# The first layer's q projected as three full 128-column tiles per head instead of four of 96

## The diff under test

For L0 the head's q columns are laid out as three tiles of 128: 96 columns of one of the first three query heads and 32 columns of the fourth. So q has six uses per head, three of them in the head before (the list `ahead`) and three in the head's own steps, where the third comes in step 2 before the value product. The load of q is eight transfers per head, which write that layout, and in the first head it stands after the second half of x. A q tile is copied out in two instructions, 96 rows and 32 rows. Which engine copies a bank goes by its place in the order instead of by its number, and a "pad" entry keeps the banks in turn. ScalarE now signals each piece of `oT_hi`, and VectorE takes the three small pieces first and the large one last. L1 keeps its four tiles. The diff, cut (left out: the waits that follow the new numbers, and the bookkeeping of banks):

```diff
@@ -48,21 +48,21 @@
         self.keys = sources * P
         self.scale = float(1.0 / np.sqrt(hd))
         self.score_banks = self.keys * G // 512
-        self.q_uses = G * 2
+        self.tiles = 3 if hd == 96 else G
+        self.q_uses = self.tiles * 2
         self.kv_uses = sources * 4
         self.proj = self.q_uses + self.kv_uses
         self.evacs = self.proj // 2
         self.v_groups = sources
 
 
-        self.tiles = 3 if hd == 96 else G
         self.double = sources == 1
 
-        self.q_steps = [(4, 5), (), (6, 7)] if sources == 2 else [(4,), (5,), (6, 7)]
+        self.q_steps = [(3, 4), (), (5,)] if sources == 2 else [(4,), (5,), (6, 7)]
 
 
         early = min(self.kv_uses, 6)
-        self.ahead = [("kv", u) for u in range(early)] + [("q", u) for u in range(4)]\
+        self.ahead = [("kv", u) for u in range(early)] + [("q", u) for u in range(self.tiles)]\
             + [("kv", u) for u in range(early, self.kv_uses)]
         n = len(self.ahead)
         self.ahead_steps = [self.ahead[:n // 2], self.ahead[n // 2:n * 3 // 4], self.ahead[n * 3 // 4:]]
@@ -71,13 +71,14 @@
         for b in range(NB):
             if b == 2:
                 order += [("q", u) for u in self.q_steps[2]]
+                order += [("pad", 0)] * (len(order) % 2)
             order += [("s", b)] * self.score_banks
             if b < 2:
                 order += [("q", u) for u in self.q_steps[b]]
+        own = order[:]
         order += self.ahead
-        assert len(order) % 4 == 0
-
-        own = order[:-len(self.ahead)]
+        order += [("pad", 1)] * (-len(order) % 4)
+
         if tail:
             at = own.index(("s", 5)) + self.score_banks
             own = own[:at] + tail
...
@@ -90,7 +91,11 @@
 
     def place(self, kind, u):
 
-        return self.ahead.index((kind, u)) if (kind, u) in self.ahead else len(self.ahead) + u - 4
+        return self.ahead.index((kind, u)) if (kind, u) in self.ahead else len(self.ahead) + u - self.tiles
+
+    def by_act(self, kind, u):
+
+        return self.place(kind, u) % 2 == 0
...
@@ -324,6 +332,24 @@
 
         ov_heads = ov[:, :].rearrange("p (g q) -> p g q", g=G)
 
+        def kv_place(L, u):
+
+            src, half = u // 4, u // 2 % 2
+            if u % 2:
+                at = src * TOK + half * HALF
+                return vT[0:L.hd, at:at + HALF], 1
+            dst = kT[0:L.hd, 0:NB * L.keys].rearrange("p (b s k) -> p b s k", b=NB, k=P)
+            return dst[:, 4 * half:4 * half + 4, src, :], 0
+
+        def q_parts(L, t, half):
+
+            at = slice(half * HALF, (half + 1) * HALF)
+            if L.tiles == G:
+                return [((slice(0, L.hd), t, at), slice(0, L.hd))]
+            third = L.hd // 3
+            return [((slice(0, L.hd), t, at), slice(0, L.hd)),
...
@@ -387,6 +414,16 @@
                 sp.wait_ge(lo_done, n)
                 sp.dma_start(raw, src).then_inc(loaded, 16)
 
+            def load_q(it):
+
+                tiles = q_raw[:, 0:1536].rearrange("p (k t c) -> p k t c", k=KT, c=P)
+                heads = A["l0_q"][it].rearrange("p (k c) -> p k c", k=KT)
+                third = heads[:, :, 3 * L0.hd:4 * L0.hd].rearrange("p k (t c) -> p k t c", t=3)
+                for k in range(KT):
+                    sp.dma_start(tiles[:, k, :, 0:L0.hd], heads[:, k, 0:3 * L0.hd].rearrange("p (t c) -> p t c", t=3))\
+                        .then_inc(q_loaded if k == KT - 1 else q_parts_loaded, 16)
+                    sp.dma_start(tiles[:, k, :, L0.hd:P], third[:, k, :, :]).then_inc(q_parts_loaded, 16)
...
@@ -394,13 +431,14 @@
             sp.dma_start(x[:, 0:4, :], A["x"][0:4].rearrange("b t d -> t b d")).then_inc(x_loaded[0], 16)
             sp.dma_start(ident[:, :], A["ident"]).then_inc(const_loaded, 16)
             sp.dma_start(gate_raw[:, :, :], A["gate"]).then_inc(const_loaded, 16)
-            sp.dma_start(q_raw[:, 0:1536], A["l0_q"][0]).then_inc(q_loaded, 16)
             sp.dma_start(x[:, 4:8, :], A["x"][4:8].rearrange("b t d -> t b d")).then_inc(x_loaded[1], 16)
+            load_q(0)
             sp.dma_start(o_raw[:, 0:1536], A["l0_o"][0]).then_inc(o_loaded, 16)
             sp.dma_start(bo_bc[:, :], A["bo"]).then_inc(bo_loaded, 16)
             with sp.Fori(1, L0.kv_heads) as it:
                 load(kv_raw[:, 0:768], A["l0_kv"][it], kv_loaded, kv_lo_done, it)
-                load(q_raw[:, 0:1536], A["l0_q"][it], q_loaded, q_lo_done, it)
+                sp.wait_ge(q_lo_done, it)
+                load_q(it)
                 load(o_raw[:, 0:1536], A["l0_o"][it], o_loaded, o_lo_done, it)
             load(kv_raw[:, 0:1024], A["fc1"], kv_loaded, kv_lo_done, FC1)
...
@@ -471,10 +509,11 @@
                     hi, lo = (cT_hi, cT_lo) if u // 4 == 0 else (xT_hi, xT_lo)
                     w = weights(kv_hi, kv_lo, 2 * L.hd, u % 2 * L.hd, L.hd)
                 else:
-                    half = u // G
+                    half = u // L.tiles
                     hi, lo = xT_hi, xT_lo
-                    w = weights(q_hi, q_lo, G * L.hd, u % G * L.hd, L.hd)
-                product(work[0:L.hd, L.bank[kind, u], :], list(zip(w, columns(hi, lo, half * HALF, HALF))))\
+                    w = weights(q_hi, q_lo, L.tiles * P, u % L.tiles * P, P)
+                rows = L.hd if kind == "kv" else P
+                product(work[0:rows, L.bank[kind, u], :], list(zip(w, columns(hi, lo, half * HALF, HALF))))\
                     .then_inc(S.proj_done, 1)
 
...
@@ -556,13 +595,14 @@
                         scores(L, S, it, i)
                         for u in L.q_steps[i]:
                             project(L, S, it, "q", u)
-                            if u == 4:
+                            if u == L.q_steps[0][0]:
                                 transpose_v(L, S, it, L.v_groups - 1)
                     elif i == 2:
                         transpose_p(L, S, it, 0)
-                        project(L, S, it, "q", 6)
+                        project(L, S, it, "q", L.q_steps[2][0])
                         values(L, S, it, 0)
-                        project(L, S, it, "q", 7)
+                        for u in L.q_steps[2][1:]:
+                            project(L, S, it, "q", u)
                         scores(L, S, it, 2)
                     elif i < NB:
                         if L.double:
...
@@ -849,27 +888,25 @@
...
-            def evac_projection(L, S, dst, bank, done, col, scale):
-                act.wait_ge(S.proj_done, done)
+            def evac_part(L, dst, src, col, scale):
                 if L.bias:
-                    act.activation(dst, work[0:L.hd, bank, :], ACT.Identity, bias=bias_now[:, col:col + 1],
-                                   scale=scale).then_inc(S.act_evac, 1)
-                else:
-                    act.activation(dst, work[0:L.hd, bank, :], ACT.Copy, scale=scale).then_inc(S.act_evac, 1)
+                    return act.activation(dst, src, ACT.Identity, bias=bias_now[:, col:col + 1], scale=scale)
+                return act.activation(dst, src, ACT.Copy, scale=scale)
 
             def evacuate(L, S, it, *uses):
 
                 for kind, u in uses:
-                    if u % 2 == 0:
+                    if L.by_act(kind, u):
+                        act.wait_ge(S.proj_done, L.projected(it, kind, u))
+                        bank = L.bank[kind, u]
                         if kind == "kv":
-                            src, half = u // 4, u // 2 % 2
-                            dst = kT[0:L.hd, 0:NB * L.keys].rearrange("p (b s k) -> p b s k", b=NB, k=P)
-                            dst = dst[:, 4 * half:4 * half + 4, src, :]
+                            dst, col = kv_place(L, u)
+                            evac_part(L, dst, work[0:L.hd, bank, :], G + col, 1.0).then_inc(S.act_evac, 1)
                         else:
-                            half, g = u // G, u % G
-                            dst = qT[0:L.hd, g, half * HALF:(half + 1) * HALF]
-                        evac_projection(L, S, dst, L.bank[kind, u], L.projected(it, kind, u),
-                                        G if kind == "kv" else g, 1.0 if kind == "kv" else L.scale)
+                            t = u % L.tiles
+                            for dst, rows in q_parts(L, t, u // L.tiles):
+                                done = evac_part(L, qT[dst], work[rows, bank, :], t, L.scale)
+                            done.then_inc(S.act_evac, 1)
 
             def evac_v(L, S, it, g):
                 act.wait_ge(S.vt_done, it * L.v_groups + (g + 1))
...
@@ -887,8 +924,7 @@
 
                 act.wait_ge(S.pv_done, it * NB + (b + 1))
                 for dst, src in o_parts(L):
-                    copy = act.activation(o_buf(L, 0, b)[dst], ov_heads[src], ACT.Copy)
-                copy.then_inc(S.o_hi_done, 1)
+                    act.activation(o_buf(L, 0, b)[dst], ov_heads[src], ACT.Copy).then_inc(S.o_hi_done, 1)
 
             def lin_hi(w):
...
@@ -935,9 +971,10 @@
```

(84 more changed lines are left out.)

## What the kernel has to compute

```python
G = H // KV                                    # 4 query heads for each k/v head, HD = 96
hidden = concatenate([context, latents], axis=1)   # 256 keys for each batch
q = (latents @ Wq.T);  k = (hidden @ Wk.T);  v = (hidden @ Wv.T)
scores = einsum('bkgqd,bksd->bkgqs', q, k) * scale
attn = softmax(scores)
out = einsum('bkgqs,bksd->bkgqd', attn, v)
return out @ Wo.T
...
x = x + _L0_xattn_ref(_layernorm(x), ctx_4096, ...)
x = x + _L0_ffn_ref(_layernorm(x), ...)
x = x + _L1_xattn_ref(_layernorm(x), ctx_4096, ...)
x = x + _L1_ffn_ref(_layernorm(x), ...)
```

## The kernel as it stood

| | |
|---|---|
| median of 3 runs | 1198.13 us (1197.75 to 1199.1) |
| profiled execution: its own time | 1199.13 us |
| profiled execution: span | 1197.0 us |
| TensorE matmuls (PE) busy | 1150.0 us, 96% of the span |
| VectorE (DVE) busy | 559.0 us, 47% |
| ScalarE (ACT) busy | 508.2 us, 42% |
| GpSimd (POOL) busy | 371.2 us, 31% |
| mean granted TensorE clock | 0.992 of full speed |

### One profiled run, no edit

The page is one execution under the profiler, slowest core; times in us unless marked ns, Lnnn a source line. Parts: engine busy times, 40 slices in busy tenths (PEclk is TensorE's granted clock), DMA queues, the critical chain, the costliest instruction groups (busy, mean ns, idle before and its releaser), DMA issues.

```text
span 1197.0 us, 15330 instructions
## 1 busy us (share of the span) xinstructions
PE 1150.0 (96%) x5574; PEld 913.0 (76%) x5574; DVE 559.0 (47%) x1013; ACT 508.2 (42%) x1382; POOL 371.2 (31%) x250
## 2 busy tenths in 40 slices
PE   6999999999999999996999999999999999999997
PEld 4777777777777768874788888888888888888774
DVE  5364356347247753258552533425234252433665
ACT  5464256247247624133451624526254352533530
POOL 3142034025024255455440512405033150322440
PEclk9999999999999999999999999999999999999998
DMA  7010001000000031210010100101001020100001
GB/s 257 1 41 27 1 26 39 0 26 26 0 19 1 1 117 60 88 36 1 32 57 1 53 35 35 53 0 54 34 35 53 0 88 0 38 35 1 1 16 71
DMA packets 10420, 43.55 MB, mean 36 GB/s; under 512 B 1332, under 2 KB 1588, under 8 KB 7700
## 3 DMA queue, kind: packets, MB, share of 16 engines
q1 hardware_dynamic: 10388, 43.12, 10.3%
HBM read 41.02 MB, written 2.10 MB: 36 GB/s over the span
## 4 chain that ended last, share of the span: by engine, by line
PE 85%; DVE 7%; ACT 4%; issue 2%; POOL 2%; DMA 0%; DVEq 0%; SPq 0%; ACTq 0%
PE work L444 15%; PE work L446 15%; PE work L445 15%; PE work L505 7%; PE yb L444 5%; PE yb L446 4%; PE yb L445 4%; PE pt L515 3%; PE ov L446 3%; PE ov L444 3%; PE ov L445 3%; PE pt L446 3%; PE pt L445 3%; PE pt L444 3%; ACT prob L932 1%
## 5 line engine op out<-in xcount | busy, mean ns | idle before, releaser
L1110 POOL TENSOR_TENSOR prob<-prob,exp_rcp 128x512 f32<-128x512 f32 (+1 forms) x96 | 127.3, 1326 | 626.9 <-DVE exp_rcp L1289 626.9
L444 PE MATMUL work<-xT_hi,q_hi 128*128 128x512 f32 (+1 forms) x448 | 181.5, 405 | 6.4 <-DVE xT_lo L1374 6.4
L932 ACT ACTIVATE prob<-work,neg_max 128x128 f32<-128x128 f32 (+1 forms) x384 | 149.2, 407 | 74.3 <-DVE neg_max L1312 73.0
L446 PE MATMUL work<-xT_hi,q_lo 128*128 128x512 f32 (+1 forms) x448 | 177.9, 397 | 0.0
L445 PE MATMUL work<-xT_lo,q_hi 128*128 128x512 f32 (+1 forms) x448 | 177.7, 397 | 0.0
L505 PE MATMUL work<-kT,qT 128*128 128x128 f32 (+1 forms) x768 | 128.2, 310 | 1.1 <-DVE qT L1226 0.9
L505 PEld LDWEIGHTS work<-kT,qT 128*128 128x128 f32 (+1 forms) x768 | 114.1, 191 | 14.4 <-issue 1.7
L884 ACT ACTIVATE pT_hi<-pt 128x512 fp32r<-128x512 f32 x128 | 73.8, 603 | 109.3 <-PE pt L515 109.2
L1342 DVE TENSOR_TENSOR oT_lo<-ov,oT_hi 32x128 fp32r<-32x128 f32 (+2 forms) x160 | 67.3, 421 | 102.8 <-ACT oT_hi L890 101.5
L444 PE MATMUL yb<-o_hi,oT_hi 128*128 128x512 f32 x224 | 94.0, 420 | 10.3 <-DVE oT_lo L1342 10.3
L444 PEld LDWEIGHTS work<-xT_hi,q_hi 128*128 128x128 f32 (+1 forms) x448 | 81.4, 182 | 28.3 <-DVE xT_lo L1374 6.8
(11 more groups left out here) (187 smaller groups left out, 2102.3 us busy)
## 6 DMA issues: line engine op xcount, KB each, us to landing
q_raw<-in_l_q SPq DMA_DIRECT2D x8, 1024.0 KB, 4.8
o_raw<-in_l_o SPq DMA_DIRECT2D x8, 1024.0 KB, 4.7
kv_raw<-in_l_kv SPq DMA_DIRECT2D x8, 515.0 KB, 3.3
q_raw<-in_l_q SPq DMA_DIRECT2D x4, 768.0 KB, 4.2
o_raw<-in_l_o SPq DMA_DIRECT2D x4, 768.0 KB, 4.2
qT<-in_ctxT SPq DMA_DIRECT2D x4, 512.0 KB, 7.0
x<-in_x SPq DMA_DIRECT2D x2, 1024.0 KB, 11.5
q_raw<-in_up SPq DMA_DIRECT2D x2, 1024.0 KB, 6.7
```

The lines of the kernel that those rows point to most:

```text
L444: pe.matmul(dst, l_hi, r_hi, start=first and k == 0, stop=False)
L446: mm = pe.matmul(dst, l_lo, r_hi, start=False, stop=last and k == n - 1)
L932: e = act.activation(prob[:, i % 2, g * L.keys:(g + 1) * L.keys], s[:, g, :], ACT.Exp, bias=neg_max[:, i % 2, g:g + 1], accum_out=exp_sum[ ...
L1110: pool.tensor_tensor(p, p, exp_rcp[:, b % 2, :].unsqueeze(2).broadcast_to([P, G, L.keys]), ALU.mult)\
```

## Expected

The prediction took TensorE, busy 96% of the span, to bound the kernel where the change acts. Sum: 1198.1 - 22.4 - 7 + 2 + 2 = 1172.7, say 1173 us, between 1166 and 1183.

## On the chip

New time over old: 0.9763, so faster.

| | before | after |
|---|---|---|
| median | 1198.06 us (4 runs, 1197.75 to 1199.1) | 1169.59 us (4 runs, 1169.32 to 1170.35) |
| profiled execution: its own time | 1199.13 us | 1169.32 us |
| profiled execution: span | 1197.0 us | 1167.5 us |
| mean granted TensorE clock | 0.992 | 0.993 |

The ratio is 0.9763, with a 95% interval of 0.9748 to 0.9779: 28.5 us faster. The page of the changed kernel (part 1, and the output products of part 5) says that TensorE has 96 matmuls fewer and is still the engine that is nearly always busy. Columns of the group: line, engine, operation, tiles, shapes, count, then busy us, mean ns, and idle us before it with its releaser.

A forecast was written before the change was run, and what follows sets the result against it.

The forecast's parts named there:

- 8 x 2.8 = 22.4 us: First attention, four heads: eight q projections of 2.8 us each go from TensorE, nearly all on the path.
- 7 us off: Output product: of TensorE's 9.9 us of waits for oT's low parts, 7 us go, as these end about 0.5 us sooner.
- The cost at the start of each head: Head's first steps, where TensorE loses 2.8 us of cover: about 0.5 us of new wait per head, 2 us added.
- The path named: Two-instruction q copies and ScalarE's earlier second q tile delay output-weight split, first pT copies, second block's softmax: 2 us.
- The cost at the kernel's start: Kernel start: q comes as eight short-row loads after x's second half, delaying ScalarE's split of q; 2 us added.
- lateness there passes to TensorE: Kernel start: ScalarE splits q ahead of the upper xT copies, so a late split delays TensorE; estimated 2 us.
- Slower by late loads of q: Every head's q weights land late through short rows: about 8 us per head, time near 1201 us; chance of slower 0.03.

## Review

### Why the prediction was right, and which terms were off

**The main cause is TensorE's own time.** In the first attention the change takes away eight q projections of twelve matmuls, and TensorE is the engine that sets the time there. With 96 repeated matmuls put back into the changed kernel, and nothing else altered, it took 1191.7 instead of 1169.6 us: 22.1 us of the 28.5 us gained. The prediction took off 8 x 2.8 = 22.4 us, read from the distance between the first matmul of one projection and what followed it; that was right. Nothing behind the first attention took part: from TensorE's first wait in the feed-forward block that follows to the end of the span, the five kernels' traces have 770.2 to 770.8 us. The count of matmuls could set the time because a matmul's price hardly depends on how many of the array's columns are used. Between starts of successive matmuls within a projection, averaged over the rows of the traces, it is 0.231 us with 96 columns and 0.233 us with 128. The Trainium skill's page "TensorE: Matmul & The Clock Gate", section "Step-by-step: what each phase is for", says that one column of the moving operand enters the array in each cycle, so that the throughput is "purely `N cycles`"; the weights' width is not in that rule. That the two distances differ by only 1% agrees; both are longer than the 213 ns that the section gives for 512 columns at 2.4 GHz.

**The second gain is the split of oT's upper and lower parts, and it was mis-sized.** These are the two parts into which the value product is split; the output product waits for both, and ScalarE now signals each piece of the upper part as it is copied. The prediction took 7 us off, of the 9.9 us that TensorE waited for the low part, oT_lo, because that would end about 0.5 us sooner. The kernel before with the split signals alone took 1189.9 us, so 8.5 us faster; the changed kernel without them took 1180.7 us, so there they are worth 11.1 us. Two things were missed.

The first is that a recorded wait is less than what it costs. Before, blocks in the middle of a head stood like this (timeline of head 0; the bracket is the idle time before the row):

```profile
86.39 1.04 PE L515 MATMUL pt<-ident,prob 128*128 128x128 f32 x8
87.81 0.47 PE L444 MATMUL yb<-o_hi,oT_hi 128*128 128x512 f32 x1 [0.39 <-DVE oT_lo L1342]
...
93.11 1.04 PE L515 MATMUL pt<-ident,prob 128*128 128x128 f32 x8
94.53 0.47 PE L444 MATMUL yb<-o_hi,oT_hi 128*128 128x512 f32 x1 [0.39 <-DVE oT_lo L1342]
```

And after, in the same view:

```profile
79.77 1.04 PE L554 MATMUL pt<-ident,prob 128*128 128x128 f32 x8
80.65 0.47 PE L482 MATMUL yb<-o_hi,oT_hi 128*128 128x512 f32 x1
...
85.94 1.04 PE L554 MATMUL pt<-ident,prob 128*128 128x128 f32 x8
86.83 0.47 PE L482 MATMUL yb<-o_hi,oT_hi 128*128 128x512 f32 x1
```

A block takes 94.53 - 87.81 = 6.72 us before and 86.83 - 80.65 = 6.18 us after; with the split signals alone, on the kernel before, it also took 6.18 us. The idle time that vanished is 0.39 us, the gain is 0.54 us. The output product now starts 0.88 us after the transposes began, before the last of them has ended in the record (0.88 against 1.04 us); with the wait it started 1.42 us after. So about 0.15 us of overlap between one group of matmuls and the next, as the record has their ends, is lost at each wait, on top of what the row shows. With ten waits gone, that makes 6.4 + 0.4 + 10 x 0.15 = 8.3 us for the split signals alone (the 0.4 us is a wait for pT_lo that went too), against the 8.5 us measured. Counted in the same way, the signals are worth 9.0 + 0.5 + 10 x 0.15 = 11.0 us in the changed kernel, where the waits fell from 13.3 to 4.3 us, against the 11.1 us measured. The same page and section of the Trainium skill says that the drain of one matmul, about 128 cycles, overlaps the start of the next, and that an isolated matmul cannot hide it. The rows agree that an overlap is lost, but they have about 0.15 us, where 128 cycles at 2.4 GHz would be 0.05 us (an estimate from the page's figure).

The second is that the two parts of the change depend on each other. The first wait for oT_lo in a head, at its second block, was 0.83 us before. With six projections but without the split signals it grew to 1.78 us. With the split signals it is 0.57 us, and 0.29 us with eight projections. So at this place the signals take 1.21 us away in the changed kernel and 0.54 us in the one before; the difference of 0.67 us in each of four heads is 2.7 us, and the two measured gains differ by 2.6 us.

Why the wait grew is seen on VectorE. These are rows of head 0, first of the kernel before, then of the changed kernel without the split signals, then of the changed kernel (its low parts of the first block begin at 64.33): the transposes of the second block's probabilities, VectorE's maximum of the third block's scores, and ScalarE's first exponential behind it.

```profile
71.40 1.04 PE L515 MATMUL pt<-ident,prob 128*128 128x128 f32 x8
71.60 1.22 DVE L1312 TENSOR_REDUCE neg_max<-work 128x4 f32<-128x1024 f32 x1 [0.99 <-PE work L505]
...
73.01 0.48 ACT L932 ACTIVATE prob<-work,neg_max 128x256 f32<-128x256 f32 x1
```

```profile
65.33 1.46 DVE L1386 TENSOR_TENSOR oT_lo<-ov,oT_hi 96x384 fp32r<-96x384 f32 x4 [0.97 <-ACT oT_hi L927]
65.51 1.04 PE L554 MATMUL pt<-ident,prob 128*128 128x128 f32 x8
...
66.82 1.23 DVE L1356 TENSOR_REDUCE neg_max<-work 128x4 f32<-128x1024 f32 x1
...
68.08 0.48 ACT L969 ACTIVATE prob<-work,neg_max 128x256 f32<-128x256 f32 x1 [0.85 <-DVE neg_max L1356]
```

```profile
65.05 1.04 PE L554 MATMUL pt<-ident,prob 128*128 128x128 f32 x8
...
65.70 1.21 DVE L1355 TENSOR_REDUCE neg_max<-work 128x4 f32<-128x1024 f32 x1
...
66.95 0.47 ACT L968 ACTIVATE prob<-work,neg_max 128x256 f32<-128x256 f32 x1 [0.17 <-DVE neg_max L1355]
```

Before, a q projection stood between the first block's value product and the third block's scores, and VectorE was done with the first block's low parts when the scores came (it waited 0.99 us for them). Now nothing stands there: VectorE takes the maximum only after the low parts, the exponentials wait for it, and ScalarE copies the second block's upper parts behind a later block's exponentials. From the transposes to the exponential it is 1.61 us before, 2.57 us without the split signals and 1.90 us with them. The 0.96 and 0.29 us more are what the wait for oT_lo grew by, 0.95 and 0.28 us. By this it is the place of TensorE's work that counts and not its amount: with the repeated projections, of which none stands between the value product and the scores, it was 1.90 us too, and the wait 0.59 us. No run put a projection back behind the value product of the changed kernel.

**The cost at the start of each head came out near its forecast, partly by luck.** The prediction added 2 us of new waits, where TensorE loses a projection's cover. Set side by side with equal numbers of matmuls and with the split signals in both, the wide tiles took 1191.7 us and the narrow ones 1189.9 us: 1.9 us. About 0.9 us of it are waits for oT_lo, which are 4.4 and 3.5 us in all: the first wait of each head is 0.3 us longer (0.56 to 0.59 instead of 0.24 to 0.29 us), and a later one in the last head 0.3 us shorter. About 0.8 us are the slightly dearer matmuls (384 x 0.002 us), which the prediction had at nothing. The path named, by which the q tiles' extra copies on ScalarE delay the split of the output weights, the first pT copies and the second block's softmax, did not become a wait: no row of TensorE's waits in the changed kernel stands there. The cost came at the second block's copies of oT, by way of VectorE's order.

**The cost at the kernel's start was wrong.** The prediction added 2 us because q's eight loads in short rows come after x and ScalarE splits q ahead of the upper xT copies. The split did start 0.43 us later, with 0.24 us of it waiting for the load. But ScalarE had room behind it: before, it sat idle 0.83 and 1.23 us ahead of the later xT copies, waiting for TensorE's transposes. TensorE's wait for xT_lo stayed at 1.41 us, and ended at 25.50 us, not later than before (26.39 us). Part of those 0.9 us may be chance: the kernel's first matmul began between 8.6 and 9.5 us in the five traces, with either order of the loads. The step that failed is "lateness there passes to TensorE": it looked at the order on ScalarE and not at the gaps after it.

**The sum.** From before: 8.5 us off for the split signals, 1.9 us on for the wide tiles, 22.1 us off for the projections, in all 28.7 us by the four kernels' medians, 28.5 us directly. These three are differences along one chain of kernels, so that they add up is no test of them. The traces give the same terms for a head: from the first wait for oT_lo in the first head to that in the second it is 97.35 us before, 95.17 us with the split signals, 95.74 us with the wide tiles as well and as many matmuls as before, and 90.13 us in the changed kernel. The forecast of 1173 us stood 3.4 us above 1169.6 us: 2 us of start-up cost that did not come, and 1.5 us too little for the split. Slower by late loads of q, the way to lose that the prediction named, did not occur: the second head's eight transfers are issued from 25.56 to 29.47 us and ScalarE takes them up at 81.38 us, and no wait for q's later loads appears on TensorE. What loading in eight pieces costs by itself was not tried.

### What to carry to other kernels

When TensorE is the bound and a tile uses 96 of 128 columns, pack the spare columns: here the price was per matmul (0.231 us with 96 columns, 0.233 us with 128), so the number of matmuls counted, and the wide tiles with their extra copies gave back 1.9 of 22.1 us. Ask of work that is taken away what it covered on the other engines: here VectorE's next maximum came to stand right behind another task. Price a wait of TensorE in the middle of a stream by the change of the period, not by the idle time of the row, which was 0.39 of 0.54 us here. Where one engine splits a tensor that another then reads piece by piece, signal each piece: on the path to the next product this gave 0.54 us per block, and 1.21 us at the block ahead of which other work was taken away.

### What was not expected of the hardware

A wait of 0.39 us in the record cost TensorE 0.54 us, since the transposes before and the product after, as the record has their ends, no longer overlapped. A matmul with 128 weight columns was 0.002 us (1%) further from the next than one with 96. And q in 128- and 384-byte rows raised the packets of the whole kernel from 10420 to 22646, with the queue's share of the DMA engines' time going only from 10.3% to 11.3%.
